# The third hop of a graph layer sums its gathered rows straight into transposed form

### What is the reference?

```python
edge_index = jnp.stack([src, dst])                       # 25,000 edges, dst sorted, 50,000 nodes
x = _layernorm(x + _L0_gnn_ref(x, edge_index, ...))      # three graph convolutions with batch norm
# _L1_gnn_ref(x, edge_row=src, edge_col=dst, edge_val=edge_weight, weight):
def spmm(v):
    return jax.ops.segment_sum(edge_val[:, None] * v[edge_col], edge_row, num_segments=n)
hops = []
h = x
for _ in range(3):
    h = spmm(h)
    hops.append(h)
X = jnp.stack([x] + hops, axis=2)
y = jnp.einsum('nik,iok->no', X, weight)                 # four products of 256 x 256
x = _layernorm(x + y)                                    # all float32
```

### What was edited?

In hop 3, `xs` becomes the stationary side and `mw` the moving side, once for each half of the features, so that the sum leaves TensorE already transposed. ScalarE copies it from `ps` into blocks 6 and 7 of `xT`; `h`, its two transposes and the stores of border rows are gone. VectorE keeps columns 0 and 127 of those blocks in `ends`. At the end `ends` is transposed to give `fr`, and the border product makes its result as columns too, added into `sT`.

```diff
@@ ScalarE, per tile
-            nc.scalar.activation(h[:, u % R7, :], ps[u % RING][:], ACT.Copy).then_inc(h_ready, 1)
+            else:
+                if u >= RING:
+                    act.wait_ge(mm_done, u - 3)
+                    act.wait_ge(ends_done, u - 3)
+                nc.scalar.activation(xT[:, u % RING, 6:8, :], ps[u % RING][:].rearrange("p (c j) -> p c j", c=2), ACT.Copy).then_inc(h_ready, 1)
...
-            nc.scalar.activation(xT[:, u % RING, 4:8, :], pT[1][:], ACT.Copy).then_inc(xb_ready, 1)
+            nc.scalar.activation(xT[:, u % RING, 4:6, :], pT[1][:, 0:2, :], ACT.Copy).then_inc(xb_ready, 1)
@@ TensorE, per tile
+            pe.wait_ge(h_ready, u + 1)                    # in product(u)
...
             for c in range(2):
-                pe.transpose(pT[1][:, c, :], ins[:, u % RING, 1, P * c:P * c + P], ident[:])
-            pe.wait_ge(h_ready, u + 1)
-            for c in range(2):
-                last = pe.transpose(pT[1][:, 2 + c, :], h[:, u % R7, P * c:P * c + P], ident[:])
+                last = pe.transpose(pT[1][:, c, :], ins[:, u % RING, 1, P * c:P * c + P], ident[:])
...
-            pe.matmul(ps[r][:], mw[:, r, :], xs[:, u % R7, 0:F], start=True, stop=True).then_inc(ps_ready, 1)
+            for c in range(2):
+                last = pe.matmul(ps[r][:, P * c:P * c + P], xs[:, u % R7, P * c:P * c + P], mw[:, r, :], start=True, stop=True)
+            last.then_inc(ps_ready, 1)
@@ VectorE, per tile
+        def keep_ends(u):
+            dve.wait_ge(h_ready, u + 1)
+            v.tensor_copy(ends[:, :, :, u], xT[:, u % RING, 6:8, 0:P:P - 1]).then_inc(ends_done, 1)
@@ SyncE, per tile (boundary) and at the end
-            sp.dma_start(edges[0, u:u + 1, 0:F], h[0:1, u % R7, :]).then_inc(stored[u % R7], 16)
-            sp.dma_start(edges[1, u:u + 1, 0:F], h[P - 1:P, u % R7, :]).then_inc(stored[u % R7], 16)
...
-            for x, t in ((0, fr), (1, lr)):
-                sp.dma_start(t[:], edges[x, :, 0:F].rearrange("(h p) f -> p h f", h=2)).then_inc(s_in, 16)
@@ TensorE, at the end
+            pe.wait_ge(ends_done, ET)
+            for x in range(2):
+                for c in range(2):
+                    last = pe.transpose(ps[x][0:H2, P * c:P * c + P], ends[:, c, 0, H2 * x:H2 * x + H2], ident[:])
+            last.then_inc(s_flip, 1)
+            pe.wait_ge(s_flipped, 2)
+            for x in range(2):
+                for c in range(2):
+                    for b in range(2):
+                        last = pe.matmul(ps[2 + x][:, P * c:P * c + H2], fr[:, b, P * c:P * c + P], later[:, b, H2 * x:H2 * x + H2], start=(b == 0), stop=(b == 1))
+            last.then_inc(s_sum, 1)
@@ VectorE, at the end
+            for x in range(2):
+                v.tensor_copy(fr[:, x, :], ps[x][0:H2, :]).then_inc(s_flipped, 1)
+            dve.wait_ge(s_sum, 1)
+            for x in range(2):
+                v.tensor_tensor(sT[:, x, 6:8, :], ps[2 + x][:].rearrange("p (c j) -> p c j", c=2)[:, :, 0:H2],
+                                ends[:, :, 1, H2 * x:H2 * x + H2], ALU.add).then_inc(s_h, 1)
```

More of the change, by code:

```diff
@@ L112, in build_program @@
         sy = sb("sy", [H2, 2, 2, XH])
-        shop = [sb(f"shop{k}", [H2, 2, F]) for k in (1, 2, 3)]
+        shop = [sb(f"shop{k}", [H2, 2, F]) for k in (1, 2)]
         nonU = sb("nonU", [P, NT])
@@ L1569, in tmp @@
                     return c2.enter_context(nc.sbuf_tensor(f"h{k}_{name}", shape, dt))
-                xs, h = tmp("xs", [P, R7, ZW if k == 1 else F]), tmp("h", [P, R7, F])
+                xs = tmp("xs", [P, R7, ZW if k == 1 else F])
                 mw = tmp("mw", [P, RING, P])
-                fr, lr = tmp("fr", [H2, 2, F]), tmp("lr", [H2, 2, F])
+                fr = tmp("fr", [H2, 2, F])
+                if k < 3:
+                    h, lr = tmp("h", [P, R7, F]), tmp("lr", [H2, 2, F])
                 ps = [c2.enter_context(nc.psum_tensor(f"h{k}_ps{b}", [P, F], F32)) for b in range(RING)]
@@ L1593, in hop_pass @@
                     in3, done3 = sems("h3_in"), sems("h3_out")
+                    ends = tmp("ends", [P, 2, 2, ET])
+                    ends_done, s_flip, s_flipped = s("ends"), s("s_flip"), s("s_flipped")
                     s_z, s_turn, s_turned, s_mm, s_var, s_sd, s_o = s("s_z"), s("s_turn"), s("s_turned"), s("s_mm"), s("s_var"), s("s_sd"), s("s_o")
@@ L1670, in _ @@
                         else:
-                            def boundary(u):
-                                sp.wait_ge(h_ready, u + 1)
-                                sp.dma_start(edges[0, u:u + 1, 0:F], h[0:1, u % R7, :]).then_inc(stored[u % R7], 16)
-                                sp.dma_start(edges[1, u:u + 1, 0:F], h[P - 1:P, u % R7, :]).then_inc(stored[u % R7], 16)
                             for u in range(ET):
@@ L1696, in evacuate @@
                             act.wait_ge(ps_ready, u + 1)
[L1697 to L1700, removed]
-                            nc.scalar.activation(h[:, u % R7, :], ps[u % RING][:], ACT.Copy).then_inc(h_ready, 1)
+                            if k < 3:
+                                if u >= R7:
+                                    act.wait_ge(stored[u % R7], 16 * (u // R7))
+                                nc.scalar.activation(h[:, u % R7, :], ps[u % RING][:], ACT.Copy).then_inc(h_ready, 1)
+                            else:
[3 more added lines that the diff above has]
+                                nc.scalar.activation(xT[:, u % RING, 6:8, :], ps[u % RING][:].rearrange("p (c j) -> p c j", c=2), ACT.Copy).then_inc(h_ready, 1)
                         def turned(u):
@@ L1774, in _ @@
                             pe.wait_ge(got[u % R7], 16 * (u // R7) + 16)
-                            pe.matmul(ps[r][:], mw[:, r, :], xs[:, u % R7, 0:F], start=True, stop=True).then_inc(ps_ready, 1)
+                            if k < 3:
+                                pe.matmul(ps[r][:], mw[:, r, :], xs[:, u % R7, 0:F], start=True, stop=True).then_inc(ps_ready, 1)
+                            else:
+                                for c in range(2):
+                                    last = pe.matmul(ps[r][:, P * c:P * c + P], xs[:, u % R7, P * c:P * c + P], mw[:, r, :], start=True, stop=True)
+                                last.then_inc(ps_ready, 1)
                             if k < 3:
@@ L1798, in _ @@
                         pe.wait_ge(h_ready, ET)
[L1799 to L1804, removed]
+                        if k < 3:
+                            pe.wait_ge(s_in, 32)
+                            for x in range(2):
+                                for c in range(2):
+                                    last = pe.matmul(ps[x][0:H2, :], later[:, c, H2 * x:H2 * x + H2], fr[:, c, :], start=(c == 0), stop=(c == 1))
+                            last.then_inc(s_sum, 1)
+                        else:
+                            pe.wait_ge(ends_done, ET)
[5 more added lines that the diff above has]
+                            for x in range(2):
+                                for c in range(2):
+                                    for b in range(2):
+                                        last = pe.matmul(ps[2 + x][:, P * c:P * c + H2], fr[:, b, P * c:P * c + P], later[:, b, H2 * x:H2 * x + H2], start=(b == 0), stop=(b == 1))
+                            last.then_inc(s_sum, 1)
                             pe.wait_ge(s_z, 32)
@@ L1807, in _ @@
                             for x in range(2):
-                                if x == 0:
-                                    pe.wait_ge(s_h, 2)
-                                else:
+                                if x == 1:
                                     pe.wait_ge(s_turned, 2)
-                                for c in range(8):
+                                for c in range(6):
                                     of = (zs, *shop)[c // 2]
@@ L1817, in _ @@
                                 pe.wait_ge(s_turned, 2 * x + 2)
+                                pe.wait_ge(s_h, 2)
                                 pe.wait_ge(ln.add_done, ET)
@@ L1868, in _ @@
                             else:
+                                if u >= 1:
+                                    keep_ends(u - 1)
                                 if u >= 4:
@@ L1891, in _ @@
                         if k == 3:
+                            keep_ends(ET - 1)
                             for u in range(ET - 3, ET):
@@ L1896, in _ @@
                                 ln.scales(dve, u, u % RING)
-                        dve.wait_ge(s_sum, 1)
-                        for x in range(2):
-                            v.tensor_tensor(shop[k - 1][:, x, :], ps[x][0:H2, :], lr[:, x, :], ALU.add).then_inc(s_h, 1)
+                        if k < 3:
+                            dve.wait_ge(s_sum, 1)
+                            for x in range(2):
+                                v.tensor_tensor(shop[k - 1][:, x, :], ps[x][0:H2, :], lr[:, x, :], ALU.add).then_inc(s_h, 1)
                         if k == 3:
```

(10 more changed lines are left out.)

### What did one profiled run look like?

One profiled execution on the slowest core, in us unless ns is written; L12 is line 12 of the kernel. 1 busy time (PEld: TensorE's weight loads), 2 busy tenths in 40 slices (PEclk: granted clock), 3 DMA queues, 4 the chain that ended last, 5 costly groups with the idle time before them and its releaser, 6 DMA issues. The chain is left out here.

```text
span 4878.4 us, 77306 instructions
## 1 busy us (share of the span) xinstructions
PE 3764.3 (77%) x17758; PEld 2893.8 (59%) x17758; DVE 2395.4 (49%) x11027; ACT 1909.0 (39%) x5298; POOL 2387.8 (49%) x2373
## 2 busy tenths in 40 slices
PE   3877677487677756664269999888799699999998
PEld 2233466366455645553147777666577588888887
DVE  4988200055433444444347777666577544444343
ACT  0055344233233312220016666666577533333332
POOL 0775446765477567773000000354455456666664
PEclk9799999799899978776569999999899899999999
DMA  3035899588677845553228888799788633333332
GB/s 119 12 45 162 301 401 367 175 255 251 178 211 214 239 128 150 146 136 93 93 86 279 281 282 286 243 270 267 208 256 254 189 110 115 113 115 114 115 115 86
DMA packets 634513, 910.26 MB, mean 187 GB/s; under 512 B 117777, under 2 KB 508480, under 8 KB 634170
## 3 DMA queue, kind: packets, MB, share of 16 engines
q1 hardware_dynamic: 526762, 683.53, 44.1%
q0 software_dynamic: 107424, 223.06, 17.1%
HBM read 602.91 MB, written 349.88 MB: 195 GB/s over the span
## 5 line engine op out<-in xcount | busy, mean ns | idle before, releaser
L1756 PE MATMUL h_pz<-l1w,h_xT 128*128 128x256 f32 x3136 | 723.7, 384 | 1.5 <-issue 1.5
L1061 PE MATMUL a_ps<-a_xs,a_mw 128*128 128x257 f32 x1176 | 454.8, 474 | 342.2 <-DVE a_mw L922 179.6
L1619 POOL DMA_INDIRECT h_xs<-z_rows,other x196 | 195.2, 996 | 1013.3 <-DVE h_xs L1826 833.7
L1756 PEld LDWEIGHTS h_pz<-l1w,h_xT 128*128 128x128 f32 x3136 | 580.1, 190 | 86.3 <-issue 1.9
L759 PEld LDWEIGHTS a_pg<-a_ty 128*128 128x128 f32 x2352 | 500.7, 214 | 101.4 <-ACT a_ty L894 5.1
L759 PE MATMUL a_pg<-a_ty 128*128 128x260 f32 (+1 forms) x2352 | 548.1, 360 | 3.8 <-ACT a_ty L894 3.8
L1619 POOL DMA_INDIRECT h_xs<-hop,idxh x392 | 396.7, 1012 | 215.6 <-PE h_ps L1775 137.4
L825 POOL DMA_INDIRECT a_xs<-l_rows,idx x392 | 398.4, 1016 | 155.7 <-issue 102.4
L1061 PEld LDWEIGHTS a_ps<-a_xs,a_mw 128*128 128x128 f32 x1176 | 202.8, 216 | 430.2 <-DVE a_mw L922 233.4
L1332 PE MATMUL z_pz<-hmap,z_xT 128*128 128x256 f32 x1568 | 421.4, 392 | 22.8 <-ACT z_xT L1382 22.2
L894 ACT ACTIVATE a_ty<-a_ty,dinv2rep 128x257 f32<-128x257 f32 x392 | 199.4, 509 | 546.7 <-DVE a_ty L935 281.9
(11 more groups left out here) (445 smaller groups left out, 7816.3 us busy)
## 6 DMA issues: line engine op xcount, KB each, us to landing
g_xr<-in_xw SPq DMA_DIRECT2D x98, 556.0 KB
l_rows<-g_xr SPq DMA_DIRECT2D x98, 556.0 KB
l_rows<-a_ty SPq DMA_DIRECT2D x392, 139.0 KB
z_hin<-l_rows SPq DMA_DIRECT2D x98, 556.0 KB
z_rows<-z_o SPq DMA_DIRECT2D x98, 520.0 KB
a_xd<-l_rows SPq DMA_DIRECT2D x392, 128.5 KB
z_xin<-in_x SPq DMA_DIRECT2D x98, 512.0 KB
n_zin<-z_rows SPq DMA_DIRECT2D x392, 128.0 KB
```

What stands on the lines that cost most here:

```text
L1061: pe.matmul(ps[u % RING][:, 0:W1], mw[:, u % RING, :], xs[:, r, 0:W1], start=True, stop=True).then_inc(ps_ready, 1)
L1619: pool.indirect_dma_start(xs[:, r, :], None, table_of, bass.IndirectOffsetOnAxis(ap=idx[:, u:u + 1], axis=0), bounds_check=top, oob_is_err ...
L1756: last = pe.matmul(pz[u % 2][:], xT[:, r, c, :], kept_w[c // 2][:, c % 2, :], start=(c == 0), stop=(c == 7))
```

### How long did it take before?

| what | value |
|---|---|
| measured time | 4877.97 us |
| profiled execution: its own time / its span | 4880.16 / 4878.4 us |
| TensorE busy over the span | 3764.3 us (77%) |
| VectorE / ScalarE / GpSimd busy | 2395.4 / 1909.0 / 2387.8 us |
| product of hop 3 (line 1756) | 723.7 us, 3136 instructions |
| sums of the three hops (line 1775) | 355.3 us, 1176 instructions |
| first sum of hop 3 / last scatter issued | at 3894.88 / 4872.31 us |
| last product of a full tile ends | at 4855.1 us |

### What happened to the run time?

The edit saved 1.1% of the run time.

The changed kernel takes 4824.33 us (median of 4 runs, 4819.0 to 4827.95), the kernel before beside it 4881.33 us. The ratio is 0.9888, interval 0.9873 to 0.9903: 57 us less, with the interval 47 to 62 us. The forecast was 40 us less, 4838 us.

The account below looks back on a forecast made before the run. The prediction took TensorE alone to bound hop 3: 4878 us, minus 42 us for transposes removed from 196 tiles, plus 2 us for the border rows at the end, gives 4838 us, range 4830 to 4850.

Parts of the forecast that it names:

- The main cause: Hop 3, each tile: dropping the two transposes of h frees 0.216 us of TensorE, 42 us over 196 tiles.
- In the third hop TensorE is the limit and nothing else is.: Hop 3: TensorE busy 399.5 of 400 us, other engines far below, so time taken off TensorE is time off the stage.
- ScalarE copies 256 columns less: Hop 3, each tile: ScalarE's copying shrinks by 256 columns; noted with no time assigned.
- Four narrow instructions for two wide ones: Hop 3, sum of gathered rows: four 128-column instructions at 0.108 us each replace two of 256 taking 0.43 us; loads hidden.
- the slow case of the prediction: Hop 3 sum: unhidden weight loads, 0.19 us per instruction, 0.76 instead of 0.43 us; kernel about 4901 us; slower given 0.04.
- VectorE's small copy: Hop 3, each tile: a tiny copy waiting for ScalarE's eviction, perhaps 0.5 us; VectorE has over 2 us to spare.
- the longer chain: Border rows at the end: four transposes, two VectorE copies, 16 matmul instructions instead of 8 before the last products; 2 us lost.

### Why was the prediction right in its direction and wrong in its size?

- **The main cause, as predicted and then some.** In hop 3 TensorE sets the pace, and the change takes 0.30 us off each of its 196 tiles (4.86 to 4.56 us in the chain of waits), about 59 us. About three quarters of that are the two transposes of h: with two transposes of the same size put back into the changed kernel, the tile takes 4.78 us and the kernel is 14 us faster than the kernel before (4860.94 against 4875.16 us), where the change was 57 us faster (4824.33 against 4881.33 us). The rest, 0.10 us a tile less 0.02 us for the narrow sum, came from TensorE no longer waiting for a copy of ScalarE's ahead of the product.
- **The step that failed: "In the third hop TensorE is the limit and nothing else is."** The prediction read busy 399.5 of 400 us as no wait at all, and priced only the removed transposes: 0.216 us a tile, 42 us. But in every tile of the kernel before the product's first weight load waited for ScalarE's copy of 512 columns (it ends at 4301.67 us, the load starts at 4301.73 us). The wait was some 0.10 us. The busy time showed no gap, because records of TensorE overlap: that of the last transposes before the product runs until 4301.90 us (4301.52 + 0.38), and the product's first begins at 4301.77 us. The kernel before with nothing changed but this wait, moved from the product's first block to its fifth, took 4857.88 us, 17.3 us less (ratio 0.9967, 0.9954 to 0.9979). The prediction did note that ScalarE copies 256 columns less, and gave it no price.
- **The two causes are apart.** The changed kernel with transposes back is 14 us faster than the kernel before; with the copy 512 columns wide as well it takes 4878.49 us, level with it (4875.16 us; ratio 1.0002, 0.9990 to 1.0015). From the first to the last tile the traces have 885.2, 928.1 and 943.3 us for the change, with the transposes back and with both back, and 944.6 us for the kernel before.
- **Four narrow instructions for two wide ones: right but for 0.02 us a tile.** They take 0.45 us against 0.43 us. The loads, 0.19 us each in their records, overlap, and the slow case of the prediction, in which they are not hidden and the sum takes 0.76 us, didn't come. The Trainium skill, "TensorE: Matmul & The Clock Gate", Part 2, says that TensorE pulls weight loads ahead of running matmuls; the trace agrees: the product's first load starts at 4304.51 us, 0.11 us ahead of its own matmul (4304.62 us) and while the record of the transposes before it runs (4304.40 to 4304.78 us).
- **VectorE's small copy: right that it is free.** It takes 0.17 us and waits 0.29 us for ScalarE, and VectorE, busy for 184.91 of 400 us, still idles for over 2 us a tile.
- **The end: 2 us forecast for the longer chain, 1.2 us measured.** From the addition of the last full tile to the last scatter it took 17.2 us before and 22.8 us after in the profiled runs, but 4.4 us of that are a granted clock that fell to 0.50 in the one and not in the other. The same new end took 18.4 us at a clock of 1.00, in the changed kernel with transposes and wide copy put back, and again with six extra matmuls in TensorE's idle time of 2.5 us. The fall doesn't follow that idle time: the first of these two has the same 2.47 us of it and kept 1.00, and the kernel before with only its wait moved, whose idle times are 1.27 and 1.13 us, fell to 0.50 (20.2 us). What brings the clock down in one execution and not in another stays open.
- **The account.** By the two profiled runs: 3.2 us because hop 3 began earlier (first load of hop rows issued at 3883.3 instead of 3886.5 us, in unchanged code), 59.4 us between the first and the last tile's transposes of hop-1 rows (3893.6 to 4778.8 us instead of 3896.9 to 4841.5 us), 1.0 us from there to the last addition, less 5.6 us at the end, makes 58 us, the difference of the spans (4878.4 and 4820.4 us). That this comes so near to the 57.0 us between the medians is in part luck: the earlier start (over six traces it varies from 3862.6 to 3890.7 us in code that is the same) and the fallen clock (4.4 us) are no effects shown to be the change's, and they nearly cancel. Without them it is 59.4 + 1.0 - 1.2 = 59.2 us, inside the measured interval of 47 to 62 us.

### What carries over to other kernels?

An engine at 100% busy isn't proof that it waits for nothing: compare the distance between starts with that of the same instructions elsewhere (sixteen matmuls in 3.46 or 3.56 us), and look whether the first weight load runs ahead of its matmul or right behind another engine's end. When a change takes work off the limiting engine, list also what it shortens on the engines that hand work back to it a little later. Before a loss is put down to an idle time that brought the clock down, look at every trace of the same code: here one with the same idle time kept its clock, and one without it lost its. A single run with the idle time filled proves nothing when runs with the idle time differ among themselves.

### What was not expected of the hardware?

A wait of 0.10 us in each tile left no idle time in the busy rows of TensorE; it could be seen in the chain's 3.56 us and in the load's start. And the granted clock at the end of the kernel was not the same from one execution to the next. Three traces have the new end with the same idle time of 2.47 us: in two of them the clock fell to 0.50 (in the change for some 10 us, its last products taking 9.42 us), and in one it stayed at 1.00 (7.07 us). Two have the old end, with idle times of 1.3 and 1.1 us: the kernel before kept 1.00, and the one with the wait moved fell to 0.50 (9.49 us). The falls cost 2.8 to 4.4 us each, more than the 1.2 us of the change's longer chain.
